# Softmax attention: query and key slots without clearing, rows of ones loaded by DMA

**Profiler page.** One profiled execution on the slowest core, in us unless ns is written; L12 is line 12 of the kernel. 1 busy time (PEld: TensorE's weight loads), 2 busy tenths in 40 slices (PEclk: granted clock), 3 DMA queues, 4 the chain that ended last, 5 costly groups with the idle time before them and its releaser, 6 DMA issues.

```text
span 528.3 us, 8213 instructions
## 1 busy us (share of the span) xinstructions
PE 323.3 (61%) x3191; PEld 207.6 (39%) x3191; DVE 287.3 (54%) x830; ACT 144.8 (27%) x256; POOL 103.0 (19%) x124
## 2 busy tenths in 40 slices
PE   2910044560589143488079934458869867999992
PEld 1510023360568141477057724213444343444452
DVE  2599853339548863264397976758757235200005
ACT  4894000000345011134021000102546743421110
POOL 0079990004000005620510051240000000000000
PEclk9965555555579756589579975855988997999997
DMA  9992041030000100602100032060130000000001
GB/s 141 280 288 63 2 157 34 5 81 1 0 1 1 70 0 30 175 10 82 49 7 1 1 50 40 14 75 4 33 31 2 3 1 0 1 1 0 1 0 41
DMA packets 34807, 23.48 MB, mean 44 GB/s; under 512 B 5776, under 2 KB 32400, under 8 KB 34576
## 3 DMA queue, kind: packets, MB, share of 16 engines
q1 hardware_dynamic: 34256, 21.90, 17.7%
q0 software_dynamic: 512, 1.05, 0.7%
HBM read 16.16 MB, written 5.11 MB: 40 GB/s over the span
## 4 chain that ended last, share of the span: by engine, by line
PE 56%; DVE 27%; DMA 6%; issue 5%; ACT 2%; POOL 2%; SPq 1%; DVEq 0%; ACTq 0%
PE ps L1724 10%; PE ps L1449 4%; PE ps L1484 3%; DVE S L507 3%; DVE work L380 3%; PE ps L1170 3%; PE ps L1012 3%; PE ps L523 3%; PE ps L349 2%; PE ps L1472 2%; PE ps L1002 2%; DVE ps L387 2%; PE ps L555 2%; PE ps L858 2%; PE ps L544 2%
## 5 line engine op out<-in xcount | busy, mean ns | idle before, releaser
L1724 PE MATMUL ps<-work,arena 128*128 128x512 f32 x128 | 55.1, 592 | 0.0
L1599 DVE TENSOR_REDUCE mS<-ps 128x2 f32<-128x512 f32 x64 | 40.4, 680 | 13.7 <-PE ps L1449 13.7
L1546 ACT ACTIVATE work<-ps 128x512 f32<-128x512 f32 x64 | 36.4, 598 | 39.9 <-PE ps L1472 39.7
L349 PE MATMUL ps<-cst,xN 128*128 128x128 f32 x40 | 10.8, 433 | 56.3 <-DVE xN L322 56.3
L358 ACT COPY xT<-ps 128x512 f32<-128x512 f32 x10 | 5.9, 585 | 133.1 <-PE ps L349 133.1
L333 DVE TENSOR_TENSOR zN<-ps,xN 128x512 f32<-128x512 f32 x4 | 2.7, 686 | 63.2 <-PE ps L1733 59.7
L1724 PEld LDWEIGHTS ps<-work,arena 128*128 128x128 f32 x128 | 24.3, 190 | 30.6 <-issue 30.6
L349 PEld LDWEIGHTS ps<-cst,xN 128*128 128x128 f32 x40 | 7.0, 178 | 59.3 <-issue 39.4
L380 POOL TENSOR_TENSOR work<-arena,work 128x480 f32<-128x480 f32 (+14 forms) x30 | 23.6, 816 | 28.3 <-DVEq L493 28.3
L536 PE MATMUL ps<-cst,work 32*16 32x32 f32 x512 | 9.9, 230 | 29.6 <-ACT work L453 27.7
L1449 PE MATMUL ps<-arena 96*128 96x256 bf16 x64 | 16.1, 356 | 12.2 <-DMA arena<-work 9.3
(11 more groups left out here) (295 smaller groups left out, 769.0 us busy)
## 6 DMA issues: line engine op xcount, KB each, us to landing
w<-in_w SPq DMA_DIRECT2D x1, 1792.0 KB, 11.9
w<-in_w SPq DMA_DIRECT2D x2, 896.0 KB, 8.9
xs_scr<-zero SPq DMA_DIRECT2D x1, 1344.0 KB, 7.4
arena<-xs_scr SPq DMA_DIRECT2D x3, 448.0 KB, 4.7
ys_scr<-arena SPq DMA_DIRECT2D x2, 576.0 KB, 3.4
arena<-in_h1T SPq DMA_DIRECT2D x1, 1024.0 KB, 6.4
arena<-in_h2T SPq DMA_DIRECT2D x1, 1024.0 KB, 8.1
work<-in_b SPq DMA_DIRECT2D x1, 896.0 KB, 4.4
```

Of the source, the lines that this page charges most:

```text
L349: nc.tensor.transpose(ps[:, banks[h], (n % 4) * P:(n % 4 + 1) * P], src[:, n, :], K("ident")).then_inc(xt_ps, 1)
L1546: e.activation(Pb[:, t % 8, :], ps[:, lbank(t), :], ACT.Exp).then_inc(ap_sb, 1)
L1599: e.tensor_reduce(mS[:, b % 2, 4 * hp + f:4 * hp + f + 3:2], ps[:, SBANK[s % 3], :].rearrange("p (h k) -> p h k", h=2), AX.X, ALU.max, neg ...
L1724: i = e.matmul(ps[:, j % 8, :], wt[:, k, m * P:(m + 1) * P], src[:, blk, k, :], start=(k == 0), stop=(k == 3))
```

**Old kernel.**

- time of the kernel, median of 3 runs: 527.29 us
- span of the profiled execution: 528.3 us
- mean granted TensorE clock: 0.766
- TensorE matmul busy: 323.3 us (61%)
- VectorE busy: 287.3 us (54%)
- ScalarE busy: 144.8 us (27%)
- GpSimd busy: 103.0 us (19%)
- chain of waits by engine: PE 56%; DVE 27%; DMA 6%; issue 5%; ACT 2%; POOL 2%

**Reference program.**

```python
def _L1_xattn_ref(query, key, value, Wq, bq, Wk, bk, Wv, bv, Wo, bo):
    NUM_HEADS = 16
    HEAD_DIM = 8
    Q = (query @ Wq + bq).reshape(b, -1, NUM_HEADS, HEAD_DIM).transpose(0, 2, 1, 3)
    K = (key @ Wk + bk).reshape(b, -1, NUM_HEADS, HEAD_DIM).transpose(0, 2, 1, 3)
    V = (value @ Wv + bv).reshape(b, -1, NUM_HEADS, HEAD_DIM).transpose(0, 2, 1, 3)
    scores = jnp.einsum('bhqd,bhkd->bhqk', Q, K) / jnp.sqrt(jnp.asarray(HEAD_DIM, dtype=jnp.float32))
    attn = jax.nn.softmax(scores, axis=-1)
    out = jnp.einsum('bhqk,bhkd->bhqd', attn, V)
    out = out.transpose(0, 2, 1, 3).reshape(b, -1, D_MODEL)
    return out @ Wo + bo

x = _layernorm(x + _L0_ffn_ref(...))      # experts
x = _layernorm(x + _L1_attn_ref(...))     # linear attention
x = _layernorm(x + _L1_xattn_ref(x, ctx_1024, ctx_1024, ...))   # softmax attention
x = _layernorm(x + _L1_ffn_ref(...))
```

**Patch.** The fills of the query and key slots are dropped, and the fill beside the values covers one column in place of 24. Scores contract over rows 0 to 47, logits over rows 0 to 50; the parts of the maxima go to query rows 48 to 50, and ones are loaded by DMA into key rows 48 to 50 of each slot from 64 extra columns of the table of constants. One slot's keys are loaded when the scratch copy of the keys is written, those of the other two once the linear attention's matmuls are done.

```diff
@@ -73,11 +73,14 @@
         CONST[name] = (at, at + a.shape[1])
         at += a.shape[1]
         cols.append(a)
+    global NCONST
+    NCONST = at
+    cols.append(np.full((P, NONES), np.array(0x3F803F80, np.uint32).view(np.float32)))
     return np.concatenate(cols, 1)
 
 
+NONES = 64
 const_table()
-NCONST = max(b for _, b in CONST.values())
 
 
 def decoder(nc, x, ctx, xT_d, ctxT_d, consts, cbf, w, out):
@@ -228,7 +231,7 @@
             e.dma_start(kT[:, :], xT_d).then_inc(ld_k, 16)
             e.dma_start(lamb[:, 0:1], w["lam_logit"].partition_broadcast(P)).then_inc(ld_lam, 16)
             e.dma_start(lamb[:, 1:2], w["eta"].partition_broadcast(P)).then_inc(ld_lam, 16)
-            e.dma_start(cst[:, :], consts).then_inc(ld_c, 16)
+            e.dma_start(cst[:, :], consts[:, 0:NCONST]).then_inc(ld_c, 16)
             e.dma_start(W0[:, :], w["W0T"]).then_inc(ld_w0, 16)
             for b in range(NB):
                 e.dma_start(kd[32 * b:32 * b + C, :, :],
@@ -1321,8 +1324,8 @@
 
 
 
-        NR = 96
-        ONES = float(np.array(0x3F803F80, np.uint32).view(np.float32))
+        NR = 48
+        NL = NR + 3
         qf = work[:, 0:T]
         qr = work[:, T:2 * T]
         qp_early = work[:, 2 * T:3 * T + T // 2].bitcast(BF16).rearrange("p (c t) -> p c t", c=3)
@@ -1352,9 +1355,9 @@
         av_ps = sem("av_ps")
         bq_ok = sem("bq_ok")
         aq_sb = sem("aq_sb")
-        slot_clear = sem("slot_clear")
         av_sb = sem("av_sb")
         vx_one = sem("vx_one")
+        k_ones = sem("key_rows_of_ones")
         qp_ok = [sem("qp_ok_first"), sem("qp_ok_rest")]
         pq_step = sem("pool_q_step")
         kp_ok = sem("kp_ok")
@@ -1408,9 +1411,6 @@
                 e.tensor_tensor(kr, kf if i == 0 else kr, kp[:, i, :], ALU.subtract).then_inc(kstep, 1)
                 e.wait_ge(kstep, n + 2)
                 n += 2
-            e.wait_ge(kp_out, 16 * NB)
-            e.memset(Qs_raw[2], 0.0).then_inc(slot_clear, 1)
-            e.memset(Ks_raw[1], ONES).then_inc(slot_clear, 1)
 
         def sync_keys(e):
             e.wait_ge(kp_ok, 1)
@@ -1420,11 +1420,7 @@
 
         def pool_softmax(e):
             e.wait_ge(lo_ps, NLH // 4)
-            e.memset(Ks_raw[0], ONES).then_inc(slot_clear, 1)
-            e.memset(Qs_raw[0], 0.0).then_inc(slot_clear, 1)
-            e.memset(Vx[:, :, :, AD:], 1.0).then_inc(vx_one, 1)
-            e.memset(Qs_raw[1], 0.0).then_inc(slot_clear, 1)
-            e.memset(Ks_raw[2], ONES).then_inc(slot_clear, 1)
+            e.memset(Vx[:, :, :, AD:AD + 1], 1.0).then_inc(vx_one, 1)
 
         def pe_values(e):
             for n in range(NT):
@@ -1467,9 +1463,12 @@
                 else:
                     e.wait_ge(ap_sb, t - 3)
                 if h == 0:
+                    if b == 0:
+                        e.wait_ge(k_ones, 16 * 9)
                     e.wait_ge(am_row[b % 2], 48 * (b // 2 + 1))
                 for f in range(HALVES):
-                    m = e.matmul(ps[:, lbank(t), f * S:(f + 1) * S], Kt[b % NSLOT][:, h, f * P:(f + 1) * P], Qt[b % NSLOT][:, h, :],
+                    m = e.matmul(ps[:, lbank(t), f * S:(f + 1) * S], Kt[b % NSLOT][0:NL, h, f * P:(f + 1) * P],
+                                 Qt[b % NSLOT][0:NL, h, :],
                                  start=True, stop=True)
                 m.then_inc(at_ps, 1)
 
@@ -1655,11 +1654,15 @@
                         e.dma_start(Qt[b % NSLOT][row:row + AD, :, :], qp(c, b)).then_inc(slot_ld[b % NSLOT], 16)
                         row += AD
 
-            e.wait_ge(slot_clear, 3)
-            load_keys(0)
-            load_keys(1)
-            e.wait_ge(slot_clear, 6)
-            load_keys(2)
+            for b in (1, 0, 2):
+                if b == 1:
+                    e.wait_ge(kp_out, 16 * NB)
+                else:
+                    e.wait_ge(lo_ps, NLH // 4)
+                for i in range(3):
+                    e.dma_start(Ks_raw[b][NR + i:NR + i + 1, :].rearrange("o (r c) -> o r c", c=NONES),
+                                consts[32 * i:32 * i + 32, NCONST:].unsqueeze(0)).then_inc(k_ones, 16)
+                load_keys(b)
             for b in range(NSLOT):
                 load_queries(b)
```

**Forecast.** The prediction put TensorE's 0.2 to 0.6 us pieces on the softmax attention's chain of waits, and VectorE's clamp on the chain before it. It summed 7.7 + 3.7 - 0.7 = 10.7 us off, giving 516.6 us, range 508 to 530.

**Effect.** Run time went up by 4.7%.

| | before | after |
|---|---|---|
| time, median of 4 runs | 525.82 us (523.91 to 538.33) | 551.55 us (547.67 to 554.53) |
| ratio, 95% interval | | 1.0471 [1.0418, 1.0524] |
| span of the profiled execution | 528.3 us | 550.8 us |
| mean granted TensorE clock | 0.766 | 0.697 |
| TensorE matmul busy, matmuls | 323.3 us, 3191 | 362.1 us, 3191 |

What follows compares the result with a forecast made beforehand.

Steps and rivals of the forecast that it cites:

- The step that failed: Softmax attention on TensorE: matmul time goes with 256 columns, so 48 or 51 rows for 96 and 128 save nothing.
- the way to the slower side: Softmax stage: half-empty matmuls keep TensorE's clock at 0.50, some 20 us back, about 537 us; slower by over 2%: 0.15.
- The wait of VectorE: End of linear attention: a clamp takes 7.88 us during GpSimd's fills, 174 ns elsewhere; 7.7 us expected back.
- The expert stage: Expert stage near 225 us: a 3.04 us copy during a fill, elsewhere 0.3; 2.7 us plus about 1 us back.
- The loads: Six more DMAs of ones among key loads, and one slot's keys loading behind the expert stores; 0.7 us charged.
- The gains: 7.7 us from VectorE's wait before the softmax attention and 3.7 us in the expert stage; net 10.7 after 0.7 for loads.

**Why the prediction was wrong.**

The prediction was 516.6 us with a range of 508 to 530; the kernel took 551.55 us.

- **The main cause.** TensorE's granted clock stays at 0.50, 1.2 GHz, through the whole softmax attention, because its scores and logits contract over 48 and 51 rows in place of 96 and 128. With the contractions cut alone, all fills and loads as before, the kernel took 560.18 us against 525.16 us (ratio 1.0644 [1.0534, 1.0754]), and the stage from the first score to the output projection 110.5 us in place of 82.0; in the changed kernel it took 111.3 us.
- **The step that failed** was "A matmul's time goes with its 256 columns, so 48 or 51 rows in place of 96 and 128 save nothing on TensorE", taken as the case for no change on TensorE. At one clock it holds: before the clock had risen, 29 matmuls went through in the first 8 us of the stage in both kernels. But cutting the rows kept the clock down, and with it a score of 256 columns takes 417 ns in place of 273. I named this as the way to the slower side and gave it 0.15.
- **The price of that way was low as well.** For a clock that stays low I wrote 20 us, 537 in all; the stage lost 29.3 us, and 1.2 us more behind it, where the output projection began at the low clock (421 ns a matmul in place of 275). Nearly every matmul behind the first 20 us of the stage ran at half the clock, and the exponentials of ScalarE, which the logits feed, waited with them.
- **The wait of VectorE** behind GpSimd's fills, 7.7 us expected back: the mechanism was right. The first score came 7.8 us nearer to the experts' last store, and with ScalarE doing the fills and the rows untouched it came just as near. The size held for the pair of executions that were profiled, and in part by luck, as the item on the gains shows. The Trainium skill, "SBUF — State Buffer", section "Who interferes with whom", says that VectorE's copy and tensor_scalar can contend with GpSimd for one pair of ports, and that the one that comes second blocks until the first has finished. The traces agree on who waits: the clamp, a TENSOR_SCALAR of 0.17 us, took 7.88 us behind fills, and with the contractions cut alone a TENSOR_TENSOR that reads PSUM kept its 0.42 us during one. On how long, the measurement goes further: that clamp waited through four fills in a row and not only through the one that was running.
- **The expert stage**, 2.7 us for a copy behind a fill plus about 1 us of lower clock: 3.2 us measured, right within half a microsecond for this pair of executions.
- **The loads** of keys and ones, 0.7 us charged: not seen. From the experts' last store to the end of the linear attention's matmuls the old kernel takes 57.9 us and the new one 58.0 us, although the new one has key loads in that time.
- **The gains** came to 3.2 + 7.8 = 11.0 us in the two profiled executions, against a net 10.7 forecast. With the fills on ScalarE and full rows the kernel took 519.79 us against 525.16 us, ratio 0.9879 [0.9786, 0.9972]. That is my estimate of what the change would have brought had it left the rows alone; it is less than my sum, which the interval only just reaches. The traces show one reason: I had read both waits off a single execution, and it was a costly one. Seven executions were profiled with GpSimd's fills in place, of kernels that differ in the contraction rows alone. From the load of the sorted tokens to the first score they took 129.4 to 134.7 us, and the kernel before, at 134.7 us, was the slowest. From the experts' last store to the first score three of them took 97.4 to 98.2 us, with one clamp of 7.42 to 7.88 us, and the other four 94.3 to 94.5 us, with a wait of about 5.5 us spread over four instructions. Without these fills the changed kernel took 123.7 us from that load to its first score, so the same change is worth 5.7 to 11.0 us there.
- The Trainium skill, "TensorE: Matmul & The Clock Gate", section "What's actually happening", says that the default state is the slow one and that the gate follows how busy TensorE has been. The first half agrees with these traces: TensorE had waited 9.3 us for the queries in the old kernel and 8.6 us in the new one, and both began the stage at 0.50. By the second alone the clock should have risen in the new kernel, and here the measurement decides: TensorE was busy 19.55 of 20 us at 0.50, and over the same stretch of the stage the same instruction stream with 96 and 128 rows ran at 1.00.

**What to carry to other kernels.**

Before you trim the contraction rows of a matmul, ask what share of the stage such matmuls make: fewer rows saved no time here at a given clock, and padding rows, even of zeros, can be what lets TensorE reach its full clock. Read the granted clock of the stage beside its busy share, and when busy is high and the clock low, suspect the shape of the matmuls. Fills that GpSimd makes beside a chain of small VectorE operations belong on an idle ScalarE: here that alone gave about 1.2% (0.3 to 2.1%). And before you take back a wait that one execution shows, look for it in a second one: here it was 7.7 us in some and about 5.5 us in others.

**What the runs showed of the hardware.**

- In this stage the clock followed the contraction rows, with a step between 64 and 72. With the rows of the scores at 48, 64, 72, 96, 100 and 128, and nothing else changed, the stage took 105.7, 99.3, 79.1, 82.0, 80.1 and 78.6 us (one trace each). With 128 rows the clock was up 2 to 3 us after the first score, with 96 rows 20 us after it, with 48 rows not before the scores had ended.
- One kind of matmul among three can hold the clock down: 48-row scores between 128-row logits and mixing matmuls kept it at 0.50 for 82 us, and it reached 1.00 within 3 us of their end.
- A clock that is already up need not stay: after a burst of 128-row matmuls the 48-row scores ran at 1.00 for some 4 us, with TensorE busy for 2.72 us of them, and were back at 0.50 within 8 us.
- How long VectorE waits for back-to-back fills of GpSimd differs between executions of the same code, and why is open. In three of seven traces one clamp waited for all the fills that were left (7.88, 7.42 and 7.42 us); in the other four it took 1.78 or 1.79 us, and three later TENSOR_SCALARs took 0.95, 1.75 to 1.76 and 1.76 us, each until a fill ended.
